# Break flags of an attention over edges turned round in DRAM, columns counted elsewhere, bias rows of the experts made between their adds

## The edit

Four things change.

1. slot_tables issues two more transfers at its end, DRAM to DRAM, which write the flags once more, as cut_steps, in the order (side, step of the chunk, chunk, slot). Nothing in slot_tables waits for them; their semaphore, reordered, is waited for by SP in edge_attend, just before the loads of cuts.
2. The 32 loads of cuts read cut_steps: for each partition one run of 3328 numbers (6656 bytes), 256 runs in all.
3. In edge_attend DVE no longer waits for cuts before it makes first and begins its loop. 20 tallies stand before the loop, the wait for cuts, the two minima and the table come in group 0, and tallies go on with ten in each of groups 1 to 6. COUNTED is 80: 40 tallies move to experts.
4. In experts y and wc have two buffers. The base of block 0 is made as before, the base of block i+1 one instruction after each add of block i.

```diff
--- before.py
+++ after.py
@@ -43,7 +43,7 @@
 BK = 40
 LATE = (60, 69)
 PUT1, PUT2 = 38, 344
-COUNTED = 3 * BK
+COUNTED = 2 * BK
 PUTS, PART = 4, BK // 4
 CN = NT * P
 CB = P * CN
@@ -264,6 +264,9 @@
                 sp.wait_ge(sames, 2)
                 sp.dma_start(g.cut_slots[0:SLOTS].rearrange("(g p l) -> p g l", g=GROUPS, l=P), cut[:]).then_inc(sent, 16)
                 sp.wait_ge(sent, 96)
+                for side in range(2):
+                    sp.dma_start(g.cut_steps[side].rearrange("r (c l) -> r c l", l=P),
+                                 g.cut_slots[side:side + SLOTS].rearrange("(c r l) -> r c l", r=W, l=P)).then_inc(g.reordered, 16)
                 sp.wait_ge(loc_out, 32)
 
             @block.vector
@@ -857,10 +860,11 @@
 
                 for n in range(Q):
                     load(n)
+                sp.wait_ge(g.reordered, 32)
                 for side in range(2):
-                    of = g.cut_slots[side:side + SLOTS].rearrange("(c r l) -> r c l", r=CS, l=P)
                     for r in range(CS):
-                        sp.dma_start(cuts[r * H:(r + 1) * H, side, :, :], of[r].partition_broadcast(H)).then_inc(cuts_in, 16)
+                        sp.dma_start(cuts[r * H:(r + 1) * H, side, :, :].rearrange("p c l -> p (c l)"),
+                                     g.cut_steps[side, r].partition_broadcast(H)).then_inc(cuts_in, 16)
                 flags = g.flag_steps.rearrange("(s c r) -> s c r", s=2, r=CS)
                 sp.wait_ge(flagged, 2)
                 with nc.allow_non_contiguous_dma("one number a step"):
@@ -1065,16 +1069,12 @@
                 o.then(v.memset(given[:], -BIG))
                 o.then(v.tensor_scalar(edge[:, 0:1], g.pidx[:], float(H), -BIG, ALU.is_lt, ALU.mult))
                 o.link(v.tensor_scalar(edge[:, 1:2], g.pidx[:], float(P - H), -BIG, ALU.is_ge, ALU.mult))
-                dve.wait_ge(cuts_in, 32 * 16)
-                for side in range(2):
-                    o.then(v.tensor_reduce(raw[:, side, :], cuts[:, side, :, :], AX_X, ALU.min))
-                o.wait()
-                for side in range(2):
-                    v.tensor_scalar(through[:, side, :], raw[:, side, :], edge[:, side:side + 1], None, ALU.min).then_inc(flagged, 1)
                 dve.wait_ge(spread, 1)
                 v.tensor_scalar(first[:], ps_a[:, 0, 0:NCH], g.pidx[:], None, ALU.is_equal).then_inc(placed, 1)
                 columns.begin(dve)
-                left = 0
+                for left in range(BK // 2):
+                    columns.tally(dve, left)
+                left = BK // 2
                 tiles = [None, None]
                 for i in range(NG + LAG + 1):
                     c, r, m = i // Q, i % Q, i - LAG
@@ -1101,9 +1101,17 @@
                     elif r == 1 and 0 < c <= NCH:
                         settle(c - 1, 0)
                         settle(c - 1, 1)
-                    for left in range(left, min(left + 10, COUNTED)):
-                        columns.tally(dve, left)
-                    left = min(left + 1, COUNTED)
+                    if i == 0:
+                        dve.wait_ge(cuts_in, 32 * 16)
+                        for side in range(2):
+                            o.then(v.tensor_reduce(raw[:, side, :], cuts[:, side, :, :], AX_X, ALU.min))
+                        o.wait()
+                        for side in range(2):
+                            v.tensor_scalar(through[:, side, :], raw[:, side, :], edge[:, side:side + 1], None, ALU.min).then_inc(flagged, 1)
+                    if i:
+                        for left in range(left, min(left + 10, COUNTED)):
+                            columns.tally(dve, left)
+                        left = min(left + 1, COUNTED)
 
             @block.tensor
             def _(pe):
@@ -2185,8 +2193,8 @@
         sb, ps, sem = ph.sb, ph.ps, ph.sem
         hid = [sb(f"hid{l}", [P, 2, dims[l + 1] // P, TOK], F32) for l in range(L)]
         b_out = sb("b_out", [P, NE, D], F32)
-        wc = sb("wc", [P, CH, NE], F32)
-        y = sb("y", [P, CH, D], F32)
+        wc = sb("wc", [P, 2, CH, NE], F32)
+        y = sb("y", [P, 2, CH, D], F32)
         columns = Columns(nc, ph, g)
         ps_h = ps("ps_h", [P, 4, 512])
         ps_y = ps("ps_y", [P, 4, 512])
@@ -2260,35 +2268,45 @@
                 columns.begin(dve)
                 dve.wait_ge(b_in, 16)
                 left = COUNTED
+
+                def copy(i):
+                    if i >= 2:
+                        dve.wait_ge(stored, i - 1)
+                    v.tensor_copy(wc[:, i % 2, :, :], wts[:, i * CH:i * CH + CH, :]).then_inc(wc_in, 1)
+                    dve.wait_ge(wc_in, i + 1)
+
+                def base(i, n):
+                    e, t = n // CH, n % CH
+                    into, by = y[:, i % 2, t, :], wc[:, i % 2, t, e:e + 1]
+                    if e == 0:
+                        ins = v.tensor_scalar(into, b_out[:, 0, :], by, None, ALU.mult)
+                    else:
+                        dve.wait_ge(based, i * NO + n - CH + 1)
+                        ins = v.scalar_tensor_tensor(into, b_out[:, e, :], by, into, ALU.mult, ALU.add)
+                    ins.then_inc(based, 1)
+
+                copy(0)
+                for n in range(NO):
+                    base(0, n)
                 for i in range(NT // CH):
-                    if i:
-                        dve.wait_ge(added, i * NO)
-                    v.tensor_copy(wc[:], wts[:, i * CH:i * CH + CH, :]).then_inc(wc_in, 1)
-                    dve.wait_ge(wc_in, i + 1)
-                    if i:
-                        dve.wait_ge(stored, i)
-                    for e in range(NE):
-                        for t in range(CH):
-                            if e == 0:
-                                ins = v.tensor_scalar(y[:, t, :], b_out[:, 0, :], wc[:, t, 0:1], None, ALU.mult)
-                            else:
-                                dve.wait_ge(based, i * NO + e * CH + t - CH + 1)
-                                ins = v.scalar_tensor_tensor(y[:, t, :], b_out[:, e, :], wc[:, t, e:e + 1], y[:, t, :], ALU.mult, ALU.add)
-                            ins.then_inc(based, 1)
+                    if i + 1 < NT // CH:
+                        copy(i + 1)
                     for n, (e, t) in enumerate(outer):
                         dve.wait_ge(made_y, i * NO + n + 1)
                         if e:
                             dve.wait_ge(added, i * NO + out_at[(e - 1, t)] + 1)
                         else:
                             dve.wait_ge(based, i * NO + NO - CH + t + 1)
-                        ins = v.scalar_tensor_tensor(y[:, t, :], ps_y[:, n % 4, 0:D], wc[:, t, e:e + 1], y[:, t, :], ALU.mult, ALU.add)
-                        ins.then_inc(added, 1)
+                        into = y[:, i % 2, t, :]
+                        v.scalar_tensor_tensor(into, ps_y[:, n % 4, 0:D], wc[:, i % 2, t, e:e + 1], into, ALU.mult, ALU.add).then_inc(added, 1)
+                        if i + 1 < NT // CH:
+                            base(i + 1, n)
                         for left in range(left, min(left + 2, EC)):
                             columns.tally(dve, left)
                         left = min(left + 1, EC)
                     dve.wait_ge(added, i * NO + NO)
                     xs = g.x[:, i * CH:i * CH + CH, :]
-                    v.tensor_tensor(xs, xs, y[:], ALU.add).then_inc(stored, 1)
+                    v.tensor_tensor(xs, xs, y[:, i % 2, :, :], ALU.add).then_inc(stored, 1)
 
 
 def to_dram(nc, pairs):
@@ -3606,6 +3624,7 @@
         g.x = sb("x", [P, NT, D])
         g.counts = dram("counts", [(NT + 1) * CB + P * BK, 1])
         g.flag_steps = dram("flag_steps", [2 * STEPS])
+        g.cut_steps = dram("cut_steps", [2, W, LOOPS * P], BF16)
         g.moe_x = g.counts[0:(NE * NT + NE) * P * (D + 2), :].rearrange("(r d) a -> r (d a)", d=D + 2)
         g.place = sb("place", [ER, EC])
         g.put_at = sb("put_at", [ER, EC], I32)
@@ -3615,6 +3634,7 @@
         g.zeros = sb("zeros", [P, CN // CH])
         g.deg = sb("deg", [P, NT])
         g.filled = nc.alloc_semaphore("filled")
+        g.reordered = nc.alloc_semaphore("reordered")
         g.listed = nc.alloc_semaphore("listed")
         g.put = [nc.alloc_semaphore(f"put{n}") for n in range(PUTS)]
         with Phase(nc) as ph:
```

## The computation

```python
# first graph layer: attention over the incoming edges of each node, 8 heads
e = leaky_relu(eh[src] + ee + et[dst])
ex = exp(e - segment_max(e, dst)[dst])
a = ex / segment_sum(ex, dst)[dst]
x = x + segment_sum(ft[src] * a[:, :, None], dst) + bias
# first feed-forward layer: 8 experts of three matrices each, all of them on every node
y = einsum('bfeh,ehd->bfed', h, Wo) + bo      # h: two hidden layers with batch norm and relu
x = x + einsum('bfed,fe->bfd', y, w)          # w: one softmax weight per node and expert
```

## Where the time went without the edit

| | us |
|---|---|
| median of 3 runs | 5555.59 (5553.29 to 5555.83) |
| time of the profiled execution | 5549.89 |
| its span | 5547.5 |
| PE busy in the span | 4314.6 (78%) |
| DVE busy | 3293.7 (59%) |
| POOL busy | 2956.9 (53%) |
| ACT busy | 1901.1 (34%) |
| mean granted clock of TensorE, as a share of full speed | 0.876 |

### One profiled run, no edit

The page is one execution under the profiler, slowest core; times in us unless marked ns, Lnnn a source line. Parts: engine busy times, 40 slices in busy tenths (PEclk is TensorE's granted clock), DMA queues, the critical chain, the costliest instruction groups (busy, mean ns, idle before and its releaser), DMA issues. The chain is left out here.

```text
span 5547.5 us, 84373 instructions
## 1 busy us (share of the span) xinstructions
PE 4314.6 (78%) x23277; PEld 3303.2 (60%) x23278; DVE 3293.7 (59%) x9997; ACT 1901.1 (34%) x4686; POOL 2956.9 (53%) x2861
## 2 busy tenths in 40 slices
PE   2477768999968888999969696475567887888788
PEld 2365546667546664776759464353555766677655
DVE  5688876774467884223432697788445554455464
ACT  1266633333147772000024343473221222122231
POOL 1477747887467771000042577673446776677600
PEclk9699978999979999999979655797789998999988
DMA  3578740000277774775746466794456887788700
GB/s 91 144 223 234 230 129 10 1 1 1 69 213 235 236 225 143 227 225 176 237 157 206 136 215 206 261 326 155 149 171 205 262 264 229 226 263 260 233 22 29
DMA packets 600658, 974.55 MB, mean 176 GB/s; under 512 B 103457, under 2 KB 404010, under 8 KB 600134
## 3 DMA queue, kind: packets, MB, share of 16 engines
q1 hardware_dynamic: 341478, 465.80, 27.1%
q0 software_dynamic: 136576, 358.73, 22.4%
q10 hardware_dynamic: 122208, 145.38, 7.3%
HBM read 713.70 MB, written 255.43 MB: 175 GB/s over the span
## 5 line engine op out<-in xcount | busy, mean ns | idle before, releaser
L3068 POOL DMA_INDIRECT max_rows<-tab,src_r x784 | 741.3, 945 | 282.2 <-issue 225.1
L408 POOL DMA_INDIRECT counts<-put_n,put_at x400 | 538.0, 1345 | 228.1 <-issue 180.6
L3165 DVE TENSOR_TENSOR_SCAN run<-same,run,ps_t 128x256 f32<-128x256 bf16 x392 | 271.4, 734 | 467.7 <-PE ps_t L3110 467.7
L3110 PE MATMUL ps_t<-ident,max_rows 128*128 128x128 f32 x3136 | 428.0, 294 | 146.0 <-DMA max_rows<-tab,src_r 145.6
L839 POOL DMA_INDIRECT edge_rows<-tab,src_a x416 | 418.0, 1005 | 189.9 <-issue 122.1
L3110 PEld LDWEIGHTS ps_t<-ident,max_rows 128*128 128x128 f32 x3136 | 396.5, 205 | 174.9 <-DMA max_rows<-tab,src_r 174.6
L1519 POOL DMA_INDIRECT late_rows<-tab,src_a x416 | 421.3, 1013 | 144.3 <-issue 117.8
L3145 ACT ACTIVATE back<-ps_b 128x512 f32<-128x512 f32 x392 | 212.9, 595 | 804.9 <-PE ps_b L3122 804.9
L1248 POOL DMA_INDIRECT pair_rows<-tab_kv,src_a x416 | 401.3, 965 | 155.4 <-issue 118.2
L2028 PE MATMUL ps_a<-side,blocks 128*128 128x512 f32 x1950 | 460.4, 392 | 0.7 <-PE ps_a L2028 0.6
L2028 PEld LDWEIGHTS ps_a<-side,blocks 128*128 128x128 f32 x1950 | 366.1, 188 | 83.1 <-issue 3.1
(11 more groups left out here) (577 smaller groups left out, 10171.2 us busy)
## 6 DMA issues: line engine op xcount, KB each, us to landing
blocks<-counts SPq DMA_DIRECT2D x390, 320.0 KB
seg_rows<-back ACTq DMA_DIRECT2D x196, 512.0 KB, 5.0
slot_rows<-late_rows SPq DMA_DIRECT2D x104, 512.0 KB
sum_rows<-slot_rows SPq DMA_DIRECT2D x104, 512.0 KB
counts<-zeros ACTq DMA_DIRECT2D x130, 320.0 KB
wf<-in_L_ffn_W SPq DMA_DIRECT2D x57, 512.0 KB, 3.6
locs<-loc_slots SPq DMA_DIRECT2D x208, 128.0 KB
att<-in_attr_g SPq DMA_DIRECT2D x196, 128.0 KB
```

The source lines that it names most:

```text
L408: nc.gpsimd.indirect_dma_start(out=g.counts, out_offset=bass.IndirectOffsetOnAxis(ap=g.put_at[:, j:j + 1], axis=0), in_=g.put_n[:, j:j + 1 ...
L3068: nc.gpsimd.indirect_dma_start(out=rows[:, b * Q + j, :], out_offset=None, in_=table, in_offset=bass.IndirectOffsetOnAxis(ap=g.src_r[:, n ...
L3110: ins = t.matmul(ps_t[:, n % R, h, at:at + P], rows[:, b * Q + 2 * h + j, c * P:(c + 1) * P], g.ident[:], start=False, stop=c == KD - 1 an ...
L3165: v.tensor_tensor_scan(run[:, b, c, 0:HG], same[:, b, 0:HG], ps_t[:, n % R, 0, c * HG:(c + 1) * HG], run[:, (b - 1) % Q, c, GP - 1:GP], AL ...
```

## On the chip

The edit saved 1.1% of the run time.

The change took the kernel from 5554.4 us (median of four executions on this chip, 5551.7 to 5555.8) to **5494.3 us** (four executions, 5491.8 to 5499.7): a ratio of 0.9894 with a 95% interval from 0.9882 to 0.9905. The profiled executions have spans of 5547.5 and 5489.9 us, 57.6 apart. The recorded forecast was 5502 us, with 5489 to 5529 as its range: the measured median lies in it, 7.7 us under the forecast. The changed kernel's own four executions spread over 7.9 us, and the profiled one is the fastest of them.

The account below looks back on a forecast made before the run. DVE was taken to bound edge_attend from 300 to 700 us, and PE, waiting for DVE's adds, experts. Terms -11 - 20 + 3 - 26 = -54 us, from the median 5555.6, gave 5502 us, range 5489 to 5529.

Parts of the forecast that it names:

- Flags turned round: edge_attend's head: long runs load the flags at 114 GB/s in 15 us, landing at 157 us; -11 us.
- A: Rival, chance 0.13: each 8-partition flag load uses half the DMA engines, 57 GB/s and 30 us, so the gain is gone.
- Tallies: edge_attend, groups 0 to 8: fifty tallies fewer behind the first weighting, about 0.40 us each; -20 us, bounds 10 and 24.
- The other way to count: Check on the tallies: groups 0 to 8 take 66.8 us, groups 8 to 16 without tallies 44.0; difference 22.8 us.
- The extra transfers: End of slot_tables: two more issues, and node_rows' first loads queue behind 832 short runs; +3 us, bounds 1 and 6.
- Base between adds: experts: PE's waits for DVE's adds go and its clock stays up; -26 us, 18.6 of it waits.
- The range of the terms: Whole kernel: terms sum to between -22 and -69 us if all ends fell on one side, mostly -40 to -66.
- B: Rival, chance 0.10: PE's lower clock or ACT's selections pace groups 0 to 8; gain there 10, total 5512 us.
- C: Rival, chance 0.08: in experts DVE falls behind, PE waits each block, clock drops; gain 5 instead of 26, total 5523 us.
- POOL in experts: experts: no effect; POOL ends 47.5 us before the phase, a cover that shrinks to 21, at worst 20 us later.
- D: Rival, chance 0.04: in experts each base instruction waits for POOL's put; +58 us there, +30 in total, 5586 us.

Follow-up runs that it names:

- base_alone: The kernel before with only the new experts part of the diff; 5532.7 us in one execution.
- count120: The changed kernel with COUNTED back at 120, so forty more tallies stay in edge_attend's loop; 5512.0 us in one execution.
- short_loads: The changed kernel without the two extra transfers, its 32 flag loads reading the old order in 256-byte runs; 5504.4 us in one execution.
- no_gathers_beside: The changed kernel with POOL held before its group 3 until the flags have landed; 5488.9 us in one execution.
- by head: The changed kernel with flags loaded in 16 transfers, one a side and head, each to 16 partitions; 5497.5 us in one execution.
- run 151: Not a follow-up run: the words end at "run", block 0's 35 base instructions in a row; 151 counts the puts behind it that overlap a base instruction.
- the last experiment: The changed kernel with 16-partition flag loads, 40 tallies before the loop, groups 4 to 6 loaded early, COUNTED 40; 5482.1 us, ratio 0.9869.

## Looking back

### Why the prediction was right, and where its terms were off

The forecast was -54 us. The two spans differ by 57.6, the medians by 60.1. The four terms act where the prediction put them, but that the sum came so close is partly luck: the flags brought 3.7 us less than forecast, the tallies 4.8 more, and the extra transfers, the base and the rest of the span another 2.5 more.

- **Flags turned round, -11:** measured -7.3. The step that failed is the rate. I gave the loads all that the loop moves beside the gathers, 114 GB/s and 15 us; they took 20.2 us, 1.70 MB at 84 GB/s, which fits loads that go to half of the engines and share them with the gathers (A, below). Over all kernels long runs bring the landing 2.6 to 8.2 us forward, so -11 was out of reach. Landing to leak stayed as it was (27.3 and 27.5), as forecast, but this is luck in part: with the same code it is 31.7 in base_alone and 32.4 in count120.
- **Tallies, -20:** measured -24.8 from w0 to w8. I took 2 us off for a low clock. From w0 to w8 the mean clock was 0.92, with 0.65 from 211 to 220 and 1.00 from 220 on, and the pace was the steady one all the same. The other way to count gave 22.8; it took 44.0 us as the pace that remains, and 42.0 remained. count120 measures the forty tallies at 17.5 us between w0 and w8, 0.44 a tally with its block end. The price was right, the deduction was wrong.
- **The extra transfers, +3:** measured +1.1, and 1.3 against short_loads, which has none. But with the reordering the loads' first issue lies between 139.2 and 141.6 us over the kernels and without it between 139.6 and 140.3, so the cost is not told from zero. The step that failed is that the next loads queue behind 832 short runs for their full time; beyond the 1.30 us of issue nothing is seen of it.
- **Base between adds, -26:** measured -27.3 in place and -26.6 alone. The term was best founded, since it came from differences within one trace. One reading is not in the row it names: that PE ran without a long pause before the wait; rows 7 show the stretch behind it, and ahead of it, from 980 to 999.4, the clock was 0.98.
- **The range of the terms:** the bounds stated with them give -22 and about -66, not -69.
- **A, the flags land no earlier:** the landing did come earlier, but the rule behind A holds (the Trainium skill, DMA: Bandwidth & Descriptors, "Why a DMA increments its semaphore by 16 and not by 1", would give an 8-partition load half the engines). The trace of no_gathers_beside agrees: 50.0% of the time of 16 engines, where loads to 16 partitions pass 60% even beside gathers. What A had wrong is the price. It let the loads on half the engines have 57 GB/s; they had 84, and 161 from 147 to 154 us with nothing beside them. The landing by head came after 16.4 us instead of 20.2, not in half the time; the gathers compete with the loads in both kernels.
- **B, another limit takes the tallies' place:** falls for 120 to 80, since weightings 0 to 8 run at the steady pace of 5.3 us each. At 40 the limit is there (42.1 us), but then the tallies ahead of w0 pay instead.
- **C, waits of experts move:** falls; 1.3 us of waits in block 0 and none in blocks 1 to 4, with the clock at 1.00.
- **POOL in experts, nothing:** right, and with more room than forecast, an idle end of 59.1 us where I had expected it to shrink to 21. I had counted on four long puts less, but set against them that the spread base instructions might block POOL as long; they did not (D).
- **D, slower:** falls. The 175 base instructions at L2285 have a median of 474 ns, against 473 before, and DVE never waited ahead of one. The puts do not yield to single ones either: behind block 0's run 151 puts overlap one, with a mean of 1227 ns and 1432 at most, and the 131 puts there that overlap none have 1211. Only the run of 35 in block 0 holds a put up, for 12.0 us:

```profile
L2285 DVE SCALAR_TENSOR_TENSOR y<-b_out,wc,y x175: 467/474/529, 844.1 to 1270.4; 128x256 f32<-128x256 f32 x175
...
L411 POOL DMA_INDIRECT counts<-put_n,put_at x400: 1182/1187/11971, 760.9 to 1455.7; - x134
```

### What to carry to other kernels

Price a list of small instructions by where it stands: forty tallies cost 17.5 us in a loop where DVE had no room and 1.1 us at most in a stage that PE bounds, and work placed between a busy engine's outputs also saves the clock that a wait would have dropped. Judge small edits by positions along the trace as well as by the total, since a stage far behind can add or take 9 us without any link to the edit that was found; and compare two kernels with the same code up to a position first, which here showed that positions at the head carry up to 5 us of spread. When a gain at the head disappears further on, look at the busy time and clock of each engine over equal work before naming a second limit; then stack several gains: here that showed that there was no such limit. Look at each DMA queue's share of the engines, too; a share that stops at one half points to transfers that use half of them.

### What was not expected of the hardware

- After the 832 four-byte writes of the flag table, data nearly stops. In 172 to 176 of the changed kernel 17 GB/s moved. In the last experiment, whose table goes out at 164.98, the engines are 0.94 busy at 29 GB/s, and it is the gathers' packets that are open so long, not the small writes:

```profile
165.00:170.00 5.00, 4.32 (x20) 4.32 (x21) 2.20 (x14) 0.28 (x1) 3.78 (x4) 0.50 0.87 50
170.00:175.00 5.00, 4.20 (x30) 3.17 (x29) 1.12 (x6) 1.35 (x2) 3.78 (x4) 0.98 0.94 29
```

```profile
q0 software_dynamic: 134, 0.39, 86.5%
q1 hardware_dynamic: 864, 0.00, 4.5%
```

  The last two lines are for 165 to 175 (queue: packets, MB, share of 16 engines). That the writes are the cause is inferred from the time alone; no run leaves them out.

- POOL keeps issuing gathers at its usual rate through that stretch, and what the head waits for are SP's transfers queued behind the table. A table written in whole rows was not tried on the chip.
- Loads to 8 partitions keep half of the 16 engines' time busy and no more (50.0% with nothing beside them), though 32 of them are issued one behind the other.
- The landing of identical loads differs by 3 us between kernels that are nearly alike up to that point (19.7 to 23.1 in six).
